# Padding transfers, state clearing and last normalising moved in an attention and experts kernel

### What is the reference?

```
xn = layernorm(x) * gamma + beta
Q, K, V = xn @ W.T + b              # 16 heads of 64
gate = silu(xn @ Wg.T + bg)
h = alpha * h + k v^T;  o = q h     # scan over 1,024 tokens, h0 = 0
x1 = layernorm(2 x + (o * gate) @ WO.T + bO)
shared = (silu(x1 @ sw1) * (x1 @ sw2)) @ sw3
w, idx = top_2(softmax(x1 @ rw + rb));  w = w / sum(w)
routed = sum over the 2 experts of w * ((silu(x1 @ ew1) * (x1 @ ew2)) @ ew3)
out = layernorm(x1 + shared + routed)
```

### Which lines change?

The 31 padding transfers, before issued in one loop between group 0 and group 1, are issued two or three at a time at the end of groups 1 to 14. The first state buffer is cleared by VectorE before the first statistics, the second by GpSimd in group 0 at head pair 3. At the start `spread` is written before the wait for the small loads, and `k_decayed` runs before the wait for all constants. In the last stage ScalarE normalises with scale and bias instead of VectorE, and GpSimd makes the bias as well as the root; ScalarE's order is silu of group g + 2, then normalising of group g.

```diff
@@ -212,12 +212,15 @@
                 sp.dma_start(flat(x_in), x[g + 1]).then_inc(x_loaded, 16)
                 save(g)
 
+            def padding(first, last):
+                for i in range(first, last):
+                    sp.dma_start(xs_dram[NEXP * REGION + P * i:NEXP * REGION + P * i + P, :], pad[:]).then_inc(padded, 16)
+
             group(0)
             sp.wait_ge(pool_tables, 1)
-            for i in range(PADS - 1):
-                sp.dma_start(xs_dram[NEXP * REGION + P * i:NEXP * REGION + P * i + P, :], pad[:]).then_inc(padded, 16)
             for g in range(1, G - 1):
                 group(g)
+                padding((PADS - 1) * (g - 1) // (G - 2), (PADS - 1) * g // (G - 2))
             residual(G - 1)
             save(G - 1)
 
@@ -536,9 +539,6 @@
             last_pad = NEXP * REGION + P * (PADS - 1)
             pool.dma_start(xs_dram[last_pad:last_pad + P, :], pad[:]).then_inc(scattered, 16)
 
-            for half in range(HALVES):
-                pool.memset(state_of[half][:], 0.0).then_inc(state_zero, 1)
-
             reciprocal_root(x_shifted, x_stats, 0, mv, ve, rstd, xneg, xbias, x_rstd)
             pool.wait_ge(tables, 1)
             pool.tensor_tensor(alpha[:], euler[:], negated[:], ALU.pow).then_inc(pool_tables, 1)
@@ -580,6 +580,8 @@
                         pool.wait_ge(x_doubled, g + 1)
                         pool.tensor_tensor(xb[:], xb[:], bo_sb[:].unsqueeze(1).to_broadcast([P, NB, P]), ALU.add)\
                             .then_inc(xb_done, 1)
+                    if p == 3 and first:
+                        pool.memset(state_of[1][:], 0.0).then_inc(state_zero, 1)
                     if p == 4 and g < G - 1:
                         reciprocal_root(x_shifted, x_stats, g + 1, mv, ve, rstd, xneg, xbias, x_rstd)
 
@@ -637,6 +639,7 @@
 
             for i in range(2):
                 dve.memset(ps_a[i][:], 0.0).then_inc(a_masked, 1)
+            dve.memset(state_of[0][:], 0.0).then_inc(state_zero, 1)
             x_statistics(0)
             dve.wait_ge(x_parts, 1)
             aggregate(bst, mv, x_stats)
@@ -667,10 +670,10 @@
             dve.tensor_tensor(to_end[:, :, 1], pw[:, 6, 0], pw[:, 5, 0], ALU.mult)
             dve.tensor_copy(to_end[:, :, 2], pw[:, 6, 0])
             then(dve.tensor_copy(to_end[:, :, 3], pw[:, 5, 0]))
+            dve.tensor_copy(spread, to_end[:].unsqueeze(3).to_broadcast([P, NP, NBL, BL])).then_inc(spread_done, 1)
             dve.wait_ge(small_loaded, 16 * len(small))
+            k_decayed(0, 0, 0)
             dve.wait_ge(consts, ALL_CONSTS)
-            dve.tensor_copy(spread, to_end[:].unsqueeze(3).to_broadcast([P, NP, NBL, BL])).then_inc(spread_done, 1)
-            k_decayed(0, 0, 0)
             v_biased(0, 0, 0)
             dve.wait_ge(spread_T, 1)
             then(dve.tensor_copy(kbar_decay[:, 0:NB], ps_o[:]))
@@ -1051,7 +1054,7 @@
         hid = state_of[HALVES - 1][:, NP - 4:NP].rearrange("p (u m) b d -> p u m (b d)", u=2)
         y_in = state_of[0][:, 0:2 * TOPK].rearrange("p (u k) b d -> p u (k b d)", u=2).rearrange("p u (b k d) -> p u b k d", b=NB, k=TOPK)
         x1_in, both, fin = kbar, gate, v_sb
-        moments, roots = [mv, mv1], [rstd, rstd1]
+        moments, roots, out_bias = [mv, mv1], [rstd, rstd1], [xbias, zbias]
         ps_h1, ps_h2, ps_d = [ps_qg, ps_kv], ps_a, [ps_o, ps_y]
         h_ready, silu_done, hid_done, d_ready = (sem(n) for n in ("h_ready", "silu_done", "hid_done", "d_ready"))
         y_loaded, stored = ([sem(f"{n}{u}") for u in range(2)] for n in ("y_loaded", "stored"))
@@ -1133,21 +1136,38 @@
 
         @block.scalar
         def _(act):
-            def group(g, u):
+            def silu(g):
                 for m in range(MH):
                     act.wait_ge(h_ready, g * MH + m + 1)
                     act.wait_ge(hid_done, g * MH + m)
                     act.activation(silu1[:, m], bank(ps_h1[m]), ACT.Silu).then_inc(silu_done, 1)
 
-            pairs_of(act, group)
+            def normalise(g, u):
+                act.wait_ge(out_rstd, g + 1)
+                for b in range(NB):
+                    last = act.activation(fin[:, u, b, :], fin[:, u, b, :], ACT.Identity, bias=out_bias[u][:, b:b + 1],
+                                          scale=roots[u][:, b:b + 1])
+                last.then_inc(normed, 1)
+
+            silu(0)
+            silu(1)
+            for g in range(G):
+                if g + 2 < G:
+                    silu(g + 2)
+                normalise(g, g % 2)
 
         @block.gpsimd
         def _(pool):
             def root(g, u):
                 pool.wait_ge(out_stats, g + 1)
+                pool.wait_ge(out_rstd, g)
                 pool.tensor_tensor(ve[:], moments[u][:, :, 1], eps[:], ALU.add).then_inc(out_shifted, 1)
-                pool.wait_ge(out_shifted, g + 1)
-                pool.tensor_tensor(roots[u][:], ve[:], mhalf[:], ALU.pow).then_inc(out_rstd, 1)
+                pool.tensor_tensor(zneg[:], zero4[:], moments[u][:, :, 0], ALU.subtract).then_inc(out_shifted, 1)
+                pool.wait_ge(out_shifted, 3 * g + 2)
+                pool.wait_ge(normed, at_least(g - 1))
+                pool.tensor_tensor(roots[u][:], ve[:], mhalf[:], ALU.pow).then_inc(out_shifted, 1)
+                pool.wait_ge(out_shifted, 3 * g + 3)
+                pool.tensor_tensor(out_bias[u][:], zneg[:], roots[u][:], ALU.mult).then_inc(out_rstd, 1)
 
             def routed_sum(g, u):
 
@@ -1170,12 +1190,6 @@
                     dve.wait_ge(silu_done, g * MH + m + 1)
                     dve.tensor_tensor(hid[:, u, m], silu1[:, m], bank(ps_h2[m]), ALU.mult).then_inc(hid_done, 1)
 
-            def normalise(g, u):
-                dve.wait_ge(out_rstd, g + 1)
-                for b in range(NB):
-                    last = dve.tensor_scalar(fin[:, u, b, :], fin[:, u, b, :], moments[u][:, b, 0:1], roots[u][:, b:b + 1], ALU.subtract, ALU.mult)
-                last.then_inc(normed, 1)
-
             def total(g, u):
                 dve.wait_ge(d_ready, g + 1)
                 dve.wait_ge(both_done, g + 1)
@@ -1195,8 +1209,7 @@
                 hidden(g + 1, 1 - u)
                 total(g, u)
                 dve.wait_ge(out_parts, g + 1)
-                if not isinstance(g, int) or g > 0:
-                    normalise(g - 1, 1 - u)
+                dve.wait_ge(out_rstd, at_least(g - 1))
                 statistics(u)
 
             hidden(0, 0)
@@ -1204,9 +1217,8 @@
             group(G - 2, 0)
             total(G - 1, 1)
             dve.wait_ge(out_parts, G)
-            normalise(G - 2, 0)
+            dve.wait_ge(out_rstd, G - 2)
             statistics(1)
-            normalise(G - 1, 1)
 
 
 # ---- launch: one core; numpy only lays the arrays out ----
```

### What does the profiler show before the change?

How to read it: one execution, slowest core, us unless ns; L and a number is a source line. 1 busy time by engine, 2 the same in 40 slices (tenths; PEclk the granted TensorE clock), 3 DMA queues, 4 the chain that set the end, 5 groups by cost and what they waited for, 6 DMA issues and landing times. The chain is left out here.

```text
span 1638.2 us, 46800 instructions
## 1 busy us (share of the span) xinstructions
PE 1535.1 (94%) x18592; PEld 1084.4 (66%) x18592; DVE 947.1 (58%) x2387; ACT 405.3 (25%) x896; POOL 862.4 (53%) x1051
## 2 busy tenths in 40 slices
PE   5998999999999999999999999999975999999896
PEld 3776677777767677777777777767753555565454
DVE  6655565666666665656666665656662333333487
ACT  1121222122222222122222122121212444444211
POOL 6443555556464565555465555555443444444465
PEclk9998999999999999999999999999987999999998
DMA  5011100000000100000000100000002222222354
GB/s 187 2 32 42 34 9 28 12 24 15 21 15 22 34 7 30 12 24 15 21 15 21 35 7 30 12 25 14 16 21 62 65 68 68 65 68 68 100 180 148
DMA packets 57892, 68.64 MB, mean 42 GB/s; under 512 B 10160, under 2 KB 42290, under 8 KB 57424
## 3 DMA queue, kind: packets, MB, share of 16 engines
q1 hardware_dynamic: 48336, 45.90, 9.1%
q0 software_dynamic: 8480, 17.13, 3.3%
q10 hardware_dynamic: 864, 2.63, 0.5%
HBM read 37.48 MB, written 28.66 MB: 40 GB/s over the span
## 5 line engine op out<-in xcount | busy, mean ns | idle before, releaser
L504 POOL TENSOR_TENSOR qd<-q_sb,q_decay 128x512 f32<-128x512 f32 (+3 forms) x512 | 427.0, 865 | 387.8 <-ACT q_sb L435 382.0
L435 ACT ACTIVATE q_sb<-ps_qg,bq_sb 128x512 f32<-128x512 f32 x128 | 87.9, 687 | 659.6 <-PE ps_qg L244 659.6
L1038 POOL DMA_INDIRECT y_dram<-ye,xs x136 | 133.6, 982 | 154.2 <-DVE ye L1027 143.5
L788 DVE TENSOR_TENSOR att<-ps_a,mask 128x512 int32<-128x512 int32 x256 | 164.6, 685 | 46.0 <-PE ps_a L270 46.0
L253 PEld LDWEIGHTS ps_kv<-wv_sb,xnT 128*128 128x128 f32 x1024 | 124.7, 192 | 94.0 <-DVE kd L622 94.0
L799 DVE SCALAR_TENSOR_TENSOR state<-state,pw,ps_s 64x256 f32<-64x256 f32 x256 | 122.6, 479 | 105.4 <-PE ps_s L288 103.6
L634 DVE TENSOR_TENSOR v_sb<-ps_kv,bv_sb 128x512 f32<-128x512 f32 x128 | 88.3, 690 | 142.2 <-PE ps_kv L253 142.2
L559 POOL DMA_INDIRECT xs_dram<-erows,slot x128 | 126.3, 987 | 68.8 <-issue 34.9
L253 PE MATMUL ps_kv<-wv_sb,xnT 128*128 128x128 f32 x1024 | 145.6, 285 | 7.6 <-DVE kd L622 7.6
L305 PE MATMUL ps_y<-wo_sb,og 128*128 128x128 f32 x1024 | 146.4, 286 | 0.0
L244 PE MATMUL ps_qg<-xnT,wq_sb 128*128 128x512 f32 x256 | 143.4, 642 | 1.0 <-issue 1.0
(11 more groups left out here) (184 smaller groups left out, 2162.8 us busy)
## 6 DMA issues: line engine op xcount, KB each, us to landing
xs<-xs_dram SPq DMA_DIRECT2D x144, 66.0 KB, 1.8
state<-y_dram SPq DMA_DIRECT2D x16, 512.0 KB, 3.7
x_in<-x SPq DMA_DIRECT2D x16, 256.0 KB, 3.4
x_res<-x SPq DMA_DIRECT2D x16, 256.0 KB, 3.2
x_dram<-erows SPq DMA_DIRECT2D x16, 256.0 KB, 2.8
kbar<-x_dram SPq DMA_DIRECT2D x16, 256.0 KB, 3.9
out<-v_sb SPq DMA_DIRECT2D x16, 256.0 KB, 2.2
xs_dram<-pad SPq DMA_DIRECT2D x39, 66.0 KB, 1.9
```

The costliest lines, as they stand in the source:

```text
L504: last = pool.tensor_tensor(qd[a][:, u], q_sb[:, u, :, BL * a:P], decay, ALU.mult)
L788: dve.tensor_tensor(att[:, h].bitcast(I32), ps_a[h][:].bitcast(I32), mask[:].unsqueeze(1).to_broadcast([P, NB, P]), ALU.bitwise_and)\
L1038: pool.indirect_dma_start(out=y_dram, out_offset=bass.IndirectOffsetOnAxis(xs[:, v, P:P + 1].bitcast(U32), 0), in_=ye[:, v, :], in_offset= ...
```

### How fast was the old version?

| what | value |
|---|---|
| time, median of 3 | 1640.55 us (1638.68 to 1640.6) |
| profiled execution, time and span | 1639.9 us, 1638.2 us |
| TensorE busy | 1535.1 us (94%) |
| VectorE busy | 947.1 us (58%) |
| GpSimd busy | 862.4 us (53%) |
| ScalarE busy | 405.3 us (25%) |
| mean granted TensorE clock | 0.98 |
| eight V matmuls (L253) in the group's next head pair, at 149.08 us | 1.12 us |
| `x_in` landed, `bg_sb` landed, `rb_sb` landed | about 5.8, 13.0, 15.7 us |
| four ScalarE activations of `xhat` | 1.65 us |

### What did the forecast say?

The prediction priced three separate waits: group 1's loads behind padding, the start's clearing, and the last stage's ring. Their terms, 10 + 4.8 + 6 = 20.8 us, took 1640.5 to about 1620 us, range 1612 to 1627.

### Faster or slower?

Run time went down by 1.5%.

The changed kernel takes 1616.45 us (median of 4, 1616.15 to 1618.25) against 1640.57 us before: 24.1 us less, ratio 0.9854 with a 95% interval of 0.9843 to 0.9866. The forecast was 1620 us in a range of 1612 to 1627. The profiled execution of the changed kernel was its longest of the four, 1618.25 us with a span of 1616.4 us, so the two spans differ by only 21.8 us (1638.2 less 1616.4).

The account below looks back on a forecast made before the run.

Parts of the forecast that it names:

- Padding term: Group 1: with padding transfers spread behind `x_in`, the loads land in time, removing idle time and a slower clock; 10 us off.
- Start term: Start: VectorE's clearing brings the first reciprocal root about 5.7 us sooner, capped by small loads and biases; 4.8 us off.
- GpSimd's second clearing: Group 0: clearing the second state buffer, half of 6.98 us, fits GpSimd's 5.4 us gap.
- Last-stage term: Last stage: normalising on ScalarE cuts a group from 5.96 us to 5.45 us over 11 groups; 6 us off.
- the ring: Last stage: load, routed sum, total, normalising, store, next load; 11.3 us for two groups, falling to about 10.9.
- the tail: End of the kernel: 0.8 us longer at root and ScalarE, but no longer behind another normalising; even.
- The sum: Whole kernel: 10 + 4.8 + 6 = 20.8 us off, from 1640.5 to about 1620 us.
- The way to slower: Last stage: ScalarE's strict order locks it into 7.5 us a group, losing 24 us; about 1645 us; slower 0.02.

### Why was the prediction right, and where its terms were off?

**Main cause.** The largest part of the 24.1 us, some 10 us, is one wait in group 1. SyncE issued 31 padding transfers in 17 us, right behind the save of `x1` and ahead of `x_res` and `x_in`. GpSimd waited 11.8 us for `x_res`, VectorE 7.0 us for `x_in`, and TensorE stood for 7.0 us, as VectorE wrote the keys `kd` that it needed only behind the statistics of `x_in`. With the padding alone spread, the kernel took 1630.2 us (ratio 0.9921) and the last stage began 9.6 us earlier. With all 31 still in one run, but put where nothing urgent followed, it took 1628.8 us (0.9907) and gained 9.8 us at the same point, though the DMA engines were 99% busy from 10 to 31 us, over most of the run. So the order in the queue was the cause, not the load.

**Padding term, 10 us forecast.** Right: 10.1 us between the two traces, from the first score matmuls to the start of the last stage. The forecast had two pieces, the 7.0 us of idle time and about 3 us for matmuls at a lower clock behind it. The granted clock was 0.50 from 136 to 142 us, right behind the idle time, and is 1.00 there now. The Trainium skill, page "TensorE: Matmul & The Clock Gate", section "What's actually happening", has TensorE's clock at half rate after idle time; the trace agrees, eight V matmuls took 2.08 us behind the gap and 1.12 us in the next head pair.

**Start term, 4.8 us forecast, 5.6 measured.** Mechanism right, size a little low. The forecast let the first reciprocal root (of layer norm, on GpSimd) come 5.7 us sooner once VectorE clears the first state buffer, and took 0.9 us of that back for small loads that land late. VectorE's clearing took 3.47 us, not the forecast 4.1, though it began at 2.85 us, not 2.0, and the root came 5.65 us earlier (its first step 7.55 against 13.20 us). The small loads did end waits, `bg_sb` one of 1.61 us and `rb_sb` one of 1.07 us, but both landed about half a microsecond earlier than in the kernel before, and the first K matmuls still came 5.39 us earlier (15.30 against 20.69 us): the loads cost 0.3 us, not 0.9. A step was left out too: `spread`, written by VectorE, took 0.69 instead of 1.66 us and no longer delayed the first keys; they came 6.2 us sooner (17.33 against 23.50 us). Done alone, the start gained 5.9 us by the ratio, 5.75 us at the first score matmuls, of which 0.6 us was given back in group 1. GpSimd's second clearing, 3.5 us in group 0, cost nothing that the traces show.

**Last-stage term, 6 us forecast.** The forecast was a ring of load, routed sum, normalising, store and next load, in which each load in the end waits for one of two groups earlier; a turn of it, two groups, was to take 10.9 us once ScalarE normalises; measured 10.84. The number was right, but not the terms behind it: 11.3 us less VectorE's total and statistics (1.6 us) and less 0.4 us of normalising, plus 0.4 us on GpSimd, makes 9.7. What is missing in them is that the whole root and bias of GpSimd come onto the ring. Between routed sum and normalising lie 1.7 us in either kernel, VectorE's total and statistics before (1617.49 to 1619.20 us) and GpSimd's root and bias after (1585.90 to 1587.62 us). So what a plain turn lost is the normalising alone, 1.65 us instead of 2.08. That is 0.2 us a group, and the 0.5 us by which a group got shorter (5.96 to 5.46 us with this stage changed alone) came out by luck in part: the forecast set a plain turn of the new ring against an average before that held longer turns. In these, VectorE's normalising took up to 3.25 us (kernel before):

```profile
1576.63 3.25 DVE v_sb L1176 x4
...
1589.40 3.16 DVE v_sb L1176 x4
...
1619.20 2.08 DVE v_sb L1176 x4
```

On ScalarE it took 1.65 us, without such stretching. The rest of the longer turns were loads of up to 4.29 us and a wait of 2.26 us for a store to land.

The 6.1 us between the two profiled executions agree with the 6 by luck as well. Alone, the last stage's change shortened it from 106.7 to 98.1 us, 8.6 us: 5.5 us in 11 groups of the ring, 2.5 us ahead of it, which the forecast had left out, and 0.5 us in the tail, which it had even. The load that starts the ring was issued 22.5 us into the stage instead of 25.1, since the normalising no longer stands behind the next group's total. In the changed kernel's profiled execution these were 3.6, 2.0 and 0.6 us, and its late transfers hid the difference.

**Was it the ring, or VectorE's load?** In the kernel before, VectorE was busy for 9.4 of the 11.3 us of a turn, and its idle time was in pieces of 0.3 to 0.7 us, so its own chain looked as good an explanation. With only SyncE's order changed, store of the group before instead of store of this one, and VectorE normalising as ever, the kernel took 1633.2 us (ratio 0.9949), the same as with the normalising on ScalarE (0.9942), and the stage 98.6 us against 98.1. So the stage's gain needed no work taken from VectorE. What the move to ScalarE bought, as the two traces have it, is a shorter normalising on the ring. Left whole, the ring still bounds the changed stage: with the stores issued by ScalarE the changed kernel took 1611.9 us and its stage 95.3 us. One more link could be cut there, and no run did: GpSimd, working in order, began the root at 1585.85 us, behind the routed sum of the next group, although VectorE's statistics for it had ended at 1583.27 us.

**The sum.** 20.8 us forecast, 24.1 measured between the medians, and 21.8 between the two profiled executions, as the changed kernel's was 1.8 us above its median. Padding alone, start alone and last stage alone gave 10.3, 4.7 and 8.0 us by span, 23.0 together. By the ratios they gave 13.0, 5.9 and 9.5 us, 28.4 together, each with about 2.6 us either way. So the parts add up within that noise, and a small overlap isn't excluded. Of what the forecast missed, 0.8 us are in the start and 2.5 us at the head of the last stage. The way to slower that was named, ScalarE's strict order locking the stage to 7.5 us a group, did not come, though the order does cost: ScalarE waited 27 us for GpSimd's bias with a Silu queued behind it.

### To carry to other kernels

A queue that issues DMAs works in order, so look at what stands behind a batch or behind a store that waits, not at how busy the engine or the DMAs are: 31 small transfers cost 10 us where they stood and nothing some 97 us earlier. Ahead of moving work to an idle engine, try to cut the ring by the order of issues alone; here that gave 8.4 us without touching the work. An engine that is busy for 9.4 of 11.3 us may still only be in step with a ring.

### What did the runs show of the hardware?

Some of VectorE's instructions that read and write only SBUF stretch while GpSimd works. Timeline of the kernel before, at the start: a scaling of 8 columns ends with GpSimd's clearing (6.27 + 6.98 = 13.25 us), which is 5.91 us for what took 0.14 us in the changed kernel, where GpSimd had nothing to clear there.

```profile
7.37 5.91 DVE L644 TENSOR_SCALAR negated<-logit 128x8 f32<-128x8 f32 x1 [0.32 <-DMA logit<-alpha_logit]
```

The same showed in the last stage, where VectorE's four normalising instructions took 1.11 us by themselves and 2.08 to 3.25 us beside GpSimd's routed sum: 25.8 us in total before, 17.9 us with the ring cut. Its `bn_stats` on the same tile, with one SBUF input, kept to 0.28 to 0.30 us each in all 64 cases of the kernel before, those beside GpSimd's root among them. The Trainium skill, page "SBUF — State Buffer", section "Who interferes with whom", says that VectorE's copies, casts and tensor-with-scalar operations can take the port pair that GpSimd uses, and that the later one then blocks for the whole instruction; the trace agrees. The section also says that a VectorE instruction outside those modes and with at most one SBUF input doesn't contend: VectorE's clearing of 4,096 columns ran beside GpSimd's own clearing of 1,056 columns, which took 0.97 us then and 0.98 us before.

Clearing cost the same on both engines: 128x4096 fp32 took 3.47 us on VectorE and 3.53 us on GpSimd.
